# Matmuls of no use on TensorE at both ends of the second row loop of a two-layer metaformer block

## The chip, the cores and the metric

One core of one Trainium2 chip runs the whole program. The metric is the device time of one execution in microseconds (us). The median of 3 runs of the kernel before is 4160.95 us (4159.97 to 4163.74).

## The reference, cut to what matters

```python
# x: (32, 56, 56, 96) f32 = 4 videos of 8 frames
# --- layer 0 ---
xn = _ln_c(x)
# temporal branch: xn @ w_ft, two depthwise 1-d convs over the 8 frames with gelu, gates, the mean over frames,
#                  mod_t = ctx_all_t @ w_ht + b_ht
# spatial branch:  q, ctx, gates = split(xn @ w_f + b_f); two depthwise 2-d convs (3x3, 5x5) with gelu, gates,
#                  gelu(mean over the frame) * gate;   mod = ctx_all @ w_h + b_h
x = x + (q * mod * mod_t) @ w_proj + b_proj
x = x + ffn(_ln_t(x), W1, b1, W2, b2)      # fp8 operands: h = relu(q(x) @ q(W1).T + b1); y = q(h) @ q(W2).T + b2
# --- layer 1 ---
g = depthwise5x5(_ln_c(x)) * alpha + bias
x = x + g * _ln_c(x) + _ln_c(x)
x = x + ffn(_ln_t(x), W1', b1', W2', b2')
```

## The kernel before, in words

Each of the 4 videos passes four stages, one after the other. The unit of the row loops is a pair of image rows of all 8 frames (112 positions, 8 frames, 96 channels); a video has R = 28 such pairs. The unit of the other two stages is a channel (96 of them).

- `rows1(v)`: first norm and projections of video v, beside the second FFN of video v-1.
- `phase_b`: the depthwise convolutions of layer 0 as matmuls with band matrices that come by DMA (helper `band`, L718), channel by channel.
- `rows2(v)`: per pair `n`, modulation and projection, then the first FFN, then the norm of layer 1.
- `phase_g`: the 5x5 convolution of layer 1, again by `band`.

After video 3, `rows1(VIDEOS)` does its second FFN alone.

The order of the work in `rows2` is written by hand, apart for each engine: a function `turn(k, f, c)` lists calls with offsets from `k`, and `turns2(v, 8, 8, turn)` runs k from -8 to R+7 = 35. Calls whose pair lies outside 0 to 27 are left out, so the first turns fill the pipeline and the last ones drain it. Each engine runs its list strictly in order and waits by semaphores (`after(engine, semaphore, value)`).

On TensorE (PE), in the order of a turn: `hid(k-5, 0)` (L544, the FFN's first matmul for half 0 of a pair), `tr_s(k-2, 1)` (L593, transposes of the spatial context), `tr_f(k-5, 1)` (L537, transposes of the FFN's input), `proj(k-3, 0)` (L638), `tr_t(k-2, 0)` (L603, transposes of the temporal context), `proj(k-3, 1)`, `y(k-6, 0)` (L552, the FFN's second matmul), `tr_t(k-2, 1)`, `mod_s(k-2, 0)` (L623), `hid(k-5, 1)`, `mod_t(k-2, 0)` (L632), `tr_f(k-4, 0)`, `tr_s(k-1, 0)`, `y(k-6, 1)`, `mod_s(k-2, 1)`, `mod_t(k-2, 1)`. The last `proj` is in turn 30; turns 31, 32 and 33 hold FFN work alone.

Ahead of `rows2`, PE waits for the end of `phase_b` and makes 8 matmuls of one column for the frame means (L756). The first `mod_s` of a video is preceded by `mean_rows` (L609), 8 matmuls whose results are added to weights by VectorE (DVE, L1180); its semaphore `c_rows` also lets the DMA queue SP begin to load q (L443) for the first pair, since the memory overlaps. ScalarE (ACT) copies what PE has transposed out of PSUM (`sT_c` L837, `tT_c` L843, `xT_f` L798), turns the FFN's hidden values to fp16 and fp8 (L803, L808), and copies y out (L813). DVE multiplies by q and by mod_t (L1069, L1074), adds the residual `c_res` (L1079, semaphore `c_out`), does bias and relu (L1035) and the last additions of the FFN (L1045, L1049), and the statistics (L300). GpSimd (POOL) centres and scales (L318, L322). After the last pair, the norm of layer 1 must be done on all rows before `phase_g` starts.

PE already has `warm(count)` (L641): `count` matmuls of the constant `tmean` with a 512 wide view of the identity, into a PSUM bank whose result nobody reads. It is used in `rows1` of video 0 alone: 12 in turn 3, 2 in each later turn. In the trace each of these f32 matmuls is two passes, so `x24` there stands for 12 calls' worth.

PSUM banks in the row loops: `F_TR` 3, `F_Y` 4, `X` 5, `Y` 6, `Z` 7. `proj(n, 1)` writes bank `X + 1`, which is `Y`, and `c_res(n, 1)` reads it; `mod_t` writes `Y` too.

Of the kernel before, what the change touches and what calls it, by code (L numbers as in the profile page):

```python
# [37 lines left out]
TP = 128  # L38
# [19 lines left out]
def after(eng, sm, value):  # L58

    if value > 0:  # L60
        eng.wait_ge(sm, START + value)
# [18 lines left out]
def metaformer(nc, x, w_f, b_f, w_ft, b_ft, k_sp0, k_sp1, k_t0, k_t1, w_h, b_h, w_ht, b_ht,  # L80
# [15 lines left out]
    def place(name, shape, dt):  # L96
        size = {F32: 4, F16: 2, FP8: 1}[dt]
        for d in shape[1:]:
            size *= d
        t = nc.alloc_sbuf_tensor_at(name, shape, dt, offset=cursor[0])  # L100
        cursor[0] += size + (-size) % 32
        return t
# [11 lines left out]
    ident = place("ident", [TP, TP], F32)  # L114
    ident8 = place("ident8", [POS, POS], FP8)
    tmean = place("tmean", [TP, TP], F32)
# [73 lines left out]
    with ExitStack() as ctx:  # L190
        def sem(name):
            return ctx.enter_context(nc.semaphore(name))

        ps = ctx.enter_context(nc.psum_tensor("ps", [128, 8, 512], F32))
# [9 lines left out]
        F_TR, F_Y, X, Y, Z = 3, 4, 5, 6, 7  # L204
# [44 lines left out]
        c_ms, c_mt, c_qm_done, c_prod_done, c_proj, c_out = (sem(n) for n in ("c_mod_s", "c_mod_t", "c_q_mod_s", "c_product", "c_projected", "c_out"))  # L249
# [24 lines left out]
        R = ROW_PAIRS  # L274
# [66 lines left out]
        def turns2(v, lead, tail, turn):  # L341

            def f(op, r, *h):
                if 0 <= r < R:
                    op(0, R * v + r, *h)

            def c(op, r, *h):
                if 0 <= r < R:
                    op(R * v + r, *h)
            for k in range(-lead, R + tail):  # L350
                turn(k, f, c)
# [166 lines left out]
        def _(pe):  # L518
# [119 lines left out]
                    mm = nc.tensor.matmul(ps[0:POS, X + h, C * j:C * j + C], c_prod[:, at:at + POS], wproj[:], start=True, stop=True)  # L638
                mm.then_inc(c_proj, 1)

            def warm(count):  # L641
                for _ in range(count):
                    nc.tensor.matmul(ps[:, F_TR, 0:4 * TP], tmean[:], ident[:].unsqueeze(1).to_broadcast([TP, 4, TP]), start=True, stop=True)

            def rows1(v):
                if v > 0:
                    after_G(pe, v - 1)
                if v < VIDEOS:
                    after(pe, a_ones, 2 * v + 2)

                def turn(k, f, a):
                    f(y, k, 0)
                    a(s_ctx, k - 1, 0)
                    a(tr_a, k, 0)
                    a(s_ctx, k - 1, 1)
                    f(hid, k + 1, 1)
                    f(tr_f, k + 2, 1)
                    f(y, k, 1)
                    a(tr_a, k, 1)
                    a(t_ctx, k - 1, 0)  # L660
                    a(q, k, 0)
                    a(t_ctx, k - 1, 1)
                    f(hid, k + 2, 0)
                    a(q, k, 1)
                    f(tr_f, k + 3, 0)

                def turn_first(k, f, a):
                    if 3 <= k < R:
                        warm(12 if k == 3 else 2)
                    a(t_ctx, k - 2, 0)  # L670
                    a(tr_a, k - 1, 1)
                    a(t_ctx, k - 2, 1)
                    a(q, k - 1, 0)
                    a(s_ctx, k - 1, 0)
                    a(q, k - 1, 1)
                    a(s_ctx, k - 1, 1)
                    a(tr_a, k, 0)

                def turn_last(k, f, a):
                    f(y, k - 2, 0)  # L680
                    f(hid, k, 0)
                    f(tr_f, k + 1, 0)
                    f(y, k - 2, 1)
                    f(hid, k, 1)
                    f(tr_f, k + 1, 1)
                turns1(v, 8, 8, turn_first if v == 0 else turn_last if v == VIDEOS else turn)

            def rows2(v):

                def turn(k, f, c):  # L690
                    f(hid, k - 5, 0)
                    c(tr_s, k - 2, 1)
                    f(tr_f, k - 5, 1)
                    c(proj, k - 3, 0)
                    c(tr_t, k - 2, 0)
                    c(proj, k - 3, 1)
                    f(y, k - 6, 0)
                    c(tr_t, k - 2, 1)
                    c(mod_s, k - 2, 0)
                    f(hid, k - 5, 1)  # L700
                    c(mod_t, k - 2, 0)
                    f(tr_f, k - 4, 0)
                    c(tr_s, k - 1, 0)
                    f(y, k - 6, 1)
                    c(mod_s, k - 2, 1)
                    c(mod_t, k - 2, 1)
                turns2(v, 8, 8, turn)

            for v in range(VIDEOS):
                rows1(v)  # L710
                after_rows1(pe, v)

                def band(bank, w, rhs):

                    o = ps[0:POS, bank, 0:NS].rearrange("p (t k) -> p t k", t=T)
                    for i, off in enumerate((0, -1, 1)):
                        lo, hi = max(0, -off), R - max(0, off)
                        mm = nc.tensor.matmul(o[:, :, lo:hi], w[:, POS * (1 - off):POS * (2 - off)], rhs(lo + off, hi + off),  # L718
                                              start=(i == 0), stop=(i == 2))
                    return mm  # L720

                def phase_b(k, j, live):
                    n = C * v + k
                    if live(3):
                        b, w = (j + 3) % DEEP, (j + 1) % 2
                        pe.wait_ge(b_wt_in[b], START + 4 * C * v + 4 * (k + 3 - b) + 16)
                        pe.wait_ge(b_tx_in, START + n + 4)
                        pe.wait_ge(b_g1t, START + n + 3)
                        nc.tensor.matmul(ps[:, 0, 0:NT], b_wt[:, b, 0:TP], b_tx[:, w, :],
                                         start=True, stop=True).then_inc(b_t1, 1)  # L730
                        pe.wait_ge(b_w0_in[b], START + 8 * C * v + 8 * (k + 3 - b) + 32)
                        pe.wait_ge(b_sx_in, START + n + 4)
                        pe.wait_ge(b_g1s, START + n + 3)
                        band(1, b_w0[:, b], lambda lo, hi: b_sx[:, w, :, lo:hi]).then_inc(b_s1, 1)
                    if live(2):
                        b, u = (j + 2) % DEEP, j % 2
                        pe.wait_ge(b_g1t, START + n + 3)
                        pe.wait_ge(b_g2t, START + n + 2)
                        nc.tensor.matmul(ps[:, 2, 0:NT], b_wt[:, b, TPITCH:TROW], g1t[:, u, :], start=True, stop=True).then_inc(b_t2, 1)
                        pe.wait_ge(b_w1_in[b], START + 8 * C * v + 8 * (k + 2 - b) + 32)  # L740
                        pe.wait_ge(b_g1s, START + n + 3)
                        if live(0):
                            pe.wait_ge(b_p2s, START + n + 1)
                            pe.wait_ge(b_sum, START + n + 1)
                        band(3 + 2 * u, b_w1[:, b], lambda lo, hi: g1s[:, u, :, lo:hi]).then_inc(b_s2, 1)
                    if live(1):
                        w = (j + 1) % 2
                        pe.wait_ge(b_g2t, START + n + 2)
                        pe.wait_ge(b_p3t, START + n)
                        nc.tensor.matmul(g3t[w], tmean[:], g2t[:, w, :], start=True, stop=True).then_inc(b_tm, 1)  # L750
                channels(pe, C, 3, phase_b)

                after_B(pe, v)

                for t in range(T):
                    mm = nc.tensor.matmul(ps[0:C, F_TR, t:t + 1], sums[:, :, t], ones[:, 0:1], start=True, stop=True)  # L756
                mm.then_inc(c_means, 1)
                after(pe, c_ones, 3 * v + 3)
                rows2(v)
                after_rows2(pe, v)  # L760

                def phase_g(k, j, live):
                    n = C * v + k
                    if live(2):
                        b = (j + 2) % DEEP
                        pe.wait_ge(g_w_in[b], START + 4 * C * v + 4 * (k + 2 - b) + 16)
                        pe.wait_ge(g_x_in, START + n + 3)
                        if live(-2):
                            pe.wait_ge(g_mul, START + n - 1)
                        band(b, b_w0[:, b], lambda lo, hi: g_x[:, b, :, lo:hi]).then_inc(g_mm, 1)  # L770
                channels(pe, C, 2, phase_g)
# [575 lines left out]
```

## Time and profile before

| | us |
|---|---|
| median of 3 runs | 4160.95 (4159.97 to 4163.74) |
| the profiled execution | 4160.61 |
| its span, first to last instruction | 4159.0 |
| PE busy | 3885.2 (93%) |
| DVE busy | 3137.6 (75%) |
| ACT busy | 3098.9 (75%) |
| POOL busy | 2196.9 (53%) |
| mean granted TensorE clock | 0.942 of full |

Busy times are sums over the span. The granted clock is the share of TensorE's full clock that the chip let through: 1.00 is 2.4 GHz and 0.50 is 1.2 GHz. In a timeline row, the number behind `x` counts instructions that were merged into the row; what stands in brackets is the time that the engine was idle before the row, and what released it.

### The profile page before, as it was taken

The numbers are of one execution on the slowest core, as the hardware profiler recorded it, in microseconds if no ns is written. First come the engines' busy times: TensorE is split into PE (matmuls) and PEld (weight loads), VectorE is DVE, ScalarE is ACT, GpSimd is POOL, SyncE is SP. The second block draws the span as 40 slices with busy tenths as digits, with TensorE's granted clock in tenths as the row PEclk, the third lists the DMA queues.
The fourth block names the chain that finished last, engine by engine and source line by source line (L and its number), as shares of the span: only waits on it lengthen the run. The fifth ranks groups of instructions, "written<-read, shape, count | busy, mean of one in ns | idle before, by whom it ended". The sixth has DMA issues, their size and how long they took to land. (4 is left out here: it accounts for less than half of the span.)

```text
span 4159.0 us, 104845 instructions
## 1 busy us (share of the span) xinstructions
PE 3885.2 (93%) x28408; PEld 3389.7 (82%) x28408; DVE 3137.6 (75%) x8872; ACT 3098.9 (75%) x6238; POOL 2196.9 (53%) x2354
## 2 busy tenths in 40 slices
PE   5999999988999999989899999998899999998977
PEld 4779988877778998879678998887777899787955
DVE  2446658978995666997996665897899566699788
ACT  2457759965997776994898775996599777699477
POOL 1125545666654553666664554566655455366665
PEclk9999999988999999989999999998999999998955
DMA  6945538324445552215344554332444555331512
GB/s 187 264 126 140 140 104 215 80 76 108 120 115 135 139 139 76 78 51 130 100 121 124 139 140 105 80 78 74 109 118 117 134 139 139 77 77 51 133 44 57
DMA packets 591959, 475.98 MB, mean 114 GB/s; under 512 B 357450, under 2 KB 570059, under 8 KB 591563
## 3 DMA queue, kind: packets, MB, share of 16 engines
q1 hardware_dynamic: 591658, 472.16, 43.2%
q8 instruction: 166, 2.72, 0.3%
q14 instruction: 135, 1.10, 0.1%
HBM read 392.16 MB, written 125.27 MB: 124 GB/s over the span
## 5 line engine op out<-in xcount | busy, mean ns | idle before, releaser
L718 PE MATMUL ps<-b_sx,b_w 112*112 112x216 f32 (+1 forms) x4608 | 932.0, 352 | 40.0 <-DMA b_w<-band_s 30.2
L718 PEld LDWEIGHTS ps<-b_sx,b_w 112*112 112x112 f32 x4608 | 820.3, 179 | 79.7 <-issue 41.6
L322 POOL TENSOR_TENSOR f_x<-f_xn,st_rstd 112x768 fp8e5<-112x768 f32 x224 | 345.9, 1544 | 646.4 <-DVE st_rstd L314 326.3
L803 ACT ACTIVATE f_h<-ps 128x1344 f16<-128x1344 f32 x448 | 575.2, 1284 | 41.3 <-PE ps L544 35.6
L318 POOL TENSOR_TENSOR f_xn<-spat,stats 112x768 f32<-112x768 f32 x224 | 515.8, 2303 | 167.1 <-DVE stats L300 164.2
L1283 POOL TENSOR_TENSOR p2t<-g2t,second 128x196 f32<-128x196 f32 x384 | 230.5, 600 | 579.7 <-ACT g2t L942 579.1
L718 PE MATMUL ps<-g1s,b_w 112*112 112x216 f32 (+1 forms) x2304 | 488.9, 348 | 0.0
L1155 DVE TENSOR_REDUCE second<-ps 112x224 f32 (+1 forms) x384 | 150.4, 392 | 432.7 <-ACT ps L944 432.7
L808 ACT ACTIVATE f_h<-f_h 128x1344 fp8e5<-128x1344 f16 x336 | 444.6, 1323 | 0.0
L718 PEld LDWEIGHTS ps<-g1s,b_w 112*112 112x112 f32 x2304 | 401.8, 176 | 15.4
L544 PE MATMUL ps<-f_xT,w1q 96*128 96x448 fp8e5 x1344 | 372.6, 390 | 41.5 <-ACT f_h L803 40.8
L552 PE MATMUL ps<-w2q,f_h 128*112 128x96 fp8e5 x5376 | 393.4, 229 | 17.1 <-ACT f_h L808 11.1
L300 DVE BATCH_NORM_STATS2 stats<-spat 112x6 f32<-112x192 f32 x1344 | 386.4, 348 | 9.7 <-POOL f_x L322 7.8
L962 ACT ACTIVATE ps<-ps,cols 112x224 f32<-112x224 f32 x384 | 196.0, 510 | 261.8 <-PE ps L718 261.8
L1035 DVE TENSOR_SCALAR f_h<-f_h,b1q 128x448 f16<-128x448 f16 x1344 | 383.6, 339 | 9.0 <-ACT f_h L803 8.9
L552 PEld LDWEIGHTS ps<-w2q,f_h 128*112 128x112 fp8e5 x5376 | 366.1, 147 | 27.3 <-ACT f_h L808 20.5
L1311 POOL TENSOR_TENSOR b_sx<-second,d_mr 112x224 f32<-112x224 f32 x384 | 294.4, 768 | 142.4 <-DVE ps L1193 141.7
L944 ACT ACTIVATE ps<-ps 112x224 f32<-112x224 f32 x384 | 128.3, 334 | 283.3 <-PE ps L718 283.3
L537 PEld LDWEIGHTS ps<-ident,f_x 112*96 112x96 fp8e5 x1792 | 168.2, 136 | 176.5 <-issue 138.6
L1049 DVE TENSOR_TENSOR spat<-spat,f_y 112x384 f32<-112x384 f32 x448 | 291.7, 652 | 0.3
L322 POOL TENSOR_TENSOR a_x<-a_x,st_rstd 112x768 f32<-112x768 f32 x112 | 166.9, 1490 | 226.7 <-DVE st_rstd L314 226.7
L798 ACT ACTIVATE f_xT<-ps 96x448 fp8e5<-96x448 f32 x448 | 239.7, 535 | 44.3 <-PE ps L537 44.3
(110 smaller groups left out, 9317.7 us busy)
## 6 DMA issues: line engine op xcount, KB each, us to landing
b_w<-band_s SPq DMA_DIRECT2D x1536, 73.5 KB
b_w<-band_s SPq DMA_DIRECT2D x384, 147.0 KB, 2.2
b_wt<-band_t SPq DMA_DIRECT2D x384, 144.0 KB, 2.2
a_x<-in_x_dram SPq DMA_DIRECT2D x112, 336.0 KB, 3.4
q_scratch<-second SPq DMA_DIRECT2D x112, 336.0 KB, 3.6
second<-q_scratch SPq DMA_DIRECT2D x112, 336.0 KB, 3.2
c_x<-in_x_dram SPq DMA_DIRECT2D x224, 168.0 KB, 2.4
out_dram<-spat SPq DMA_DIRECT2D x112, 336.0 KB, 3.2
```

What stands on the lines that cost most here:

```text
L300: op = nc.vector.bn_stats(stats[:, s.slot + n % 2, i, :], src[:, 2 * i:2 * i + 2, :].rearrange("p t c -> p c t"))
L318: nc.gpsimd.tensor_tensor(dst, src, wide(moment(s.slot + n % 2, 1)), ALU.subtract).then_inc(s.centred, 1)
L322: nc.gpsimd.tensor_tensor(dst, src, wide(st_rstd[:, s.slot + n % 2, :]), ALU.mult, **cast).then_inc(s.normed, 1)
L544: mm = nc.tensor.matmul(ps[:, m, 0:HALF], w1q[l][:, 128 * m:128 * m + 128], f_xT[:, half(h)], start=True, stop=True)
L552: mm = nc.tensor.matmul(ps[0:POS, F_Y, C * j:C * j + C], f_h8[:, h, m, POS * j:POS * j + POS], w2q[l][:, m, :], start=(m == 0), stop=(m == ...
L718: mm = nc.tensor.matmul(o[:, :, lo:hi], w[:, POS * (1 - off):POS * (2 - off)], rhs(lo + off, hi + off), start=(i == 0), stop=(i == 2))
L798: nc.scalar.activation(f_xT[:, half(h)], ps[0:C, F_TR, 0:HALF], ACT.Copy, saturate=False).then_inc(sF[l].xT, 1)
L803: nc.scalar.activation(f_h16[:, h], ps[:, 0:HB, 0:HALF], ACT.Copy).then_inc(sF[l].h16, 1)
L808: nc.scalar.activation(f_h8[:, h], f_h16[:, h], ACT.Copy, saturate=False).then_inc(sF[l].h8[h], 1)
L1035: op = nc.vector.tensor_scalar(f_h16[:, h, m, :], f_h16[:, h, m, :], b1q[l][:, m:m + 1], 0.0, ALU.add, ALU.max)
L1049: nc.vector.tensor_tensor(x_half(n, h), x_half(n, h), f_y[:, h], ALU.add).then_inc(sF[l].out, 1)
L1311: nc.gpsimd.tensor_tensor(g_x[:, (j + 3) % DEEP], xn1[:, :, :, bass.ds(k + 3, 1)].rearrange("p t k o -> p t (k o)"), d_mr[:], ALU.subtract ...
```

## The change

`warm` gets a bank as second argument. Six calls' matmuls are put behind the frame means and ahead of `rows2`, and three more ahead of each of turns 31, 32 and 33, behind a wait for the last `c_out` of the video (the bank Y must have been read). All write bank `Y`. This happens for each of the 4 videos: 15 matmuls each, 60 in all.

```diff
-            def warm(count):
+            def warm(count, bank=F_TR):
                 for _ in range(count):
-                    nc.tensor.matmul(ps[:, F_TR, 0:4 * TP], tmean[:], ident[:].unsqueeze(1).to_broadcast([TP, 4, TP]), start=True, stop=True)
+                    nc.tensor.matmul(ps[:, bank, 0:4 * TP], tmean[:], ident[:].unsqueeze(1).to_broadcast([TP, 4, TP]), start=True, stop=True)
...
                 def turn(k, f, c):
+                    if R + 3 <= k < R + 6:
+                        after(pe, c_out, 2 * R * v + 2 * R)
+                        warm(3, Y)
                     f(hid, k - 5, 0)
...
                 mm.then_inc(c_means, 1)
+                warm(6, Y)
                 after(pe, c_ones, 3 * v + 3)
                 rows2(v)
```

PE, where `rows2` begins: the frame means (L756 before, L759 now), then the transposes of the first pair (L593, L603) and `mean_rows` (L609). Before, the first row is followed at once by the second:

```order
 L593 MATMUL ps<-ident,spat 99x112 x8
 L603 MATMUL ps<-ident,second 96x128 x7
```

Now six matmuls stand between them:

```order
+L759 MATMUL ps<-cols,second 96x1 x8
+L643 MATMUL ps<-ident,tmean 128x512 x6
 L593 MATMUL ps<-ident,spat 99x112 x8
 L603 MATMUL ps<-ident,second 96x128 x7
```

Nothing else has moved there; the six stand ahead of everything that PE does for the first pair.

PE, turns 31 to 33 in the changed kernel (L544 is `hid`, L537 `tr_f`, L552 `y`):

```order
765 L643 MATMUL ps<-ident,tmean 128x512 x3
766 L544 MATMUL ps<-f_xT,w1q_60 128x448 x3
767 L537 MATMUL ps<-ident_57,f_x_91 96x112 x4
768 L552 MATMUL ps<-w2q_62,f_h_94 112x96 x12
769 L544 MATMUL ps<-f_xT,w1q_60 128x448 x3
770 L537 MATMUL ps<-ident_57,f_x_91 96x112 x4
771 L552 MATMUL ps<-w2q_62,f_h_94 112x96 x12
772 L643 MATMUL ps<-ident,tmean 128x512 x3
773 L544 MATMUL ps<-f_xT,w1q_60 128x448 x3
777 L552 MATMUL ps<-w2q_62,f_h_94 112x96 x12
778 L643 MATMUL ps<-ident,tmean 128x512 x3
779 L552 MATMUL ps<-w2q_62,f_h_94 112x96 x24
```

Rows 765, 772 and 778 are new; the useful rows keep their order, and each block of three stands ahead of the useful rows of its turn: `hid` of pair 26, `hid` of pair 27, `y` of pair 27.

## Rows read from the trace of the kernel before

**Rows 1.** The page: busy time of PE, and the granted clock in 40 slices.

```profile
PE 3885.2 (93%) x28408; PEld 3389.7 (82%) x28408; DVE 3137.6 (75%) x8872; ACT 3098.9 (75%) x6238; POOL 2196.9 (53%) x2354
...
PEclk9999999988999999989999999998999999998955
```

**Rows 2.** Windows, middle of rows2 of video 0: busy by engine, clock, DMA share.

```profile
620.00:845.00 225.00, 224.83 (x2202) 189.92 (x2201) 207.36 (x619) 213.55 (x341) 128.48 (x91) 1.00 0.54 142
```

**Rows 3.** Timeline of PE where rows2 of video 0 begins.

```profile
592.32 3.00 PE L756 MATMUL ps<-cols,second 112*96 112x1 f32 x16 [2.85 <-DVE second L1174]
595.18 1.05 PE L593 MATMUL ps<-ident,spat 112*99 112x112 f32 x4
596.92 1.07 PE L593 MATMUL ps<-ident,spat 112*99 112x112 f32 x4 [0.69 <-ACT c_sT L837]
...
601.06 2.87 PE L609 MATMUL ps<-wh,second 96*100 96x96 f32 x16
...
608.42 1.70 PE L623 MATMUL ps<-c_sT,c_wh 100*96 100x112 f32 x8
...
611.89 1.02 PE L638 MATMUL ps<-wproj,c_prod 97*112 97x96 f32 x8 [0.33 <-DVE c_prod L1074]
```

**Rows 4.** Windows on the frame means of videos 2 and 3.

```profile
2569.30:2572.20 2.90, 2.89 (x17) 2.90 (x17) 0.00 (x0) 0.00 (x0) 2.41 (x3) 0.59 0.00 0
3558.40:3561.30 2.90, 2.85 (x16) 2.88 (x17) 0.00 (x0) 0.00 (x0) 2.41 (x3) 0.73 0.00 0
```

**Rows 5.** Timeline of PE, rows2 of video 3: its beginning and last matmul group.

```profile
3567.18 2.86 PE L609 MATMUL ps<-wh,second 96*100 96x96 f32 x16
...
3572.30 0.55 PE L593 MATMUL ps<-ident,spat 112*99 112x112 f32 x4
3574.44 0.98 PE L623 MATMUL ps<-c_sT,c_wh 100*96 100x112 f32 x8 [1.59 <-DVE c_prod L1069]
...
3576.89 1.03 PE L638 MATMUL ps<-wproj,c_prod 97*112 97x96 f32 x8 [0.33 <-DVE c_prod L1074]
...
3838.77 1.33 PE L552 MATMUL ps<-w2q,f_h 128*112 128x96 fp8e5 x12 [0.67 <-ACT f_y L813]
```

**Rows 6.** Timeline of PE, the 12 calls of warm in rows1 of video 0.

```profile
63.53 1.70 PE L569 MATMUL ps<-a_xT,wf 97*96 97x448 f32 x2
...
67.25 10.79 PE L643 MATMUL ps<-ident,tmean 128*128 128x512 f32 x24
77.88 1.03 PE L584 MATMUL ps<-wft,a_xB 97*128 97x99 f32 x8
```

**Rows 7.** Windows of 10 us from the first matmul after a long idle time.

```profile
277.20:287.20 10.00, 9.99 (x39) 8.89 (x40) 1.86 (x5) 6.57 (x16) 2.61 (x5) 0.71 0.65 177
...
3850.10:3860.10 10.00, 10.00 (x46) 9.24 (x47) 4.76 (x11) 3.49 (x7) 4.47 (x7) 0.84 0.37 96
```

**Rows 8.** Timeline of PE, drain of rows2 of video 0 and start of phase_g.

```profile
855.79 0.74 PE L544 MATMUL ps<-f_xT,w1q 96*128 96x448 fp8e5 x3 [0.20 <-ACT f_xT L798]
...
859.46 1.01 PE L544 MATMUL ps<-f_xT,w1q 96*128 96x448 fp8e5 x3 [1.26 <-ACT f_h L803]
861.67 0.61 PE L537 MATMUL ps<-ident,f_x 112*96 112x112 fp8e5 x4 [1.20 <-POOL f_x L322]
...
863.19 1.32 PE L544 MATMUL ps<-f_xT,w1q 96*128 96x448 fp8e5 x3
...
868.65 1.33 PE L552 MATMUL ps<-w2q,f_h 128*112 128x96 fp8e5 x12 [0.31 <-ACT f_y L813]
871.77 1.36 PE L552 MATMUL ps<-w2q,f_h 128*112 128x96 fp8e5 x12 [1.79 <-ACT f_h L808]
873.80 1.33 PE L552 MATMUL ps<-w2q,f_h 128*112 128x96 fp8e5 x12 [0.67 <-ACT f_y L813]
885.22 20.01 PE L718 MATMUL ps<-b_sx,b_w 112*112 112x224 f32 x93 [10.09 <-DMA b_w<-band_s]
```

**Rows 9.** Windows, drain of rows2 of video 0.

```profile
860.00:875.00 15.00, 10.20 (x76) 7.47 (x74) 14.56 (x39) 12.48 (x17) 8.13 (x8) 0.50 0.00 1
```

## The prediction

> **What bounds the kernel now.** I read the page first. PE is busy in 93% of the span, and the granted clock is near full nearly everywhere, with dips and a tail at half [rows 1]. So time is bought on PE where it is late, and the question is what the two edges of `rows2` are waiting for. In the middle of `rows2` PE is busy for 224.83 of 225 us at full clock, ACT for 213.55 [rows 2]: there is no slack on PE in which a delay at the start of the loop could be made up. The trace shows this a second way. From the first `proj` to the last `y` of a video takes 873.80 - 611.89 = 261.91 us in video 0 [rows 3, 8] and 3838.77 - 3576.89 = 261.88 us in video 3 [rows 5], though from `mean_rows` to the first `proj` video 3 took 9.71 us and video 0 took 10.83. What is won or lost ahead of the first `proj` stays.
>
> At the start, PE waits 2.85 us for the end of `phase_b`, makes the frame means in 3.00 us, and goes on at 595.18 without a wait [rows 3]. Then four groups of transposes and four copies on ACT follow in turn (the wait of 0.69 us for ACT is one of three), and `mean_rows` starts at 601.06. The clock has already fallen when the frame means end: over them it averages 0.59 and 0.73 in videos 2 and 3, with the other two between [rows 4]. So in all four videos it fell after the frame means had begun, and before the place where the six matmuls now stand.
>
> At the end, the clock is 0.50 from 860 to 875, and PE is busy for 10.20 of those 15 us [rows 9]. Behind the last `y` come 10.09 us of idle time before `phase_g` [rows 8].
>
> **The price of a call.** The 12 calls (24 passes) begin at 67.25 and the next work at 77.88: 10.63 us, of which the first fraction ran at half, so 0.43 to 0.44 us a pass and 0.87 us a call at full clock [rows 6]. At half clock I take twice that, 1.73 us; the nearest row is a 448 wide pair of passes at half, 1.70 us [rows 6].
>
> **The start, step by step.** The six are in PE's queue ahead of all work for the first pair, and PE did not wait there: nothing hides them. At full clock they add 6 x 0.87 = 5.2 us; at half 10.4 us. They begin at half, as shown. How long until dense work brings the clock back? In the five places where PE starts dense work after idling, the mean clock over the first 10 us is 0.71 to 0.84 [rows 7]. That is (1 - 0.71) x 2 x 10 = 5.8 us at half at most and 3.2 us at least. During c us at half, half the work gets done, so the six take 5.2 + c/2 = 6.8 to 8.1 us. I take 7.5.
>
> Against this stand three gains, if the clock then is full:
> - The four transpose groups: 1.05 us at half, 0.55 at full [rows 3, 5], so 3 x 0.5 and about 0.3 for the short last one, 1.8 us. ACT's copies and waits between them stay.
> - `mean_rows`: 2.87 us at half [rows 3]. Eight passes of `mod_s` fall from 1.70 to 0.98 us [rows 3, 5]; by that, 16 passes save about 1.3 us.
> - After it, nearly nothing until the second `mod_s`. From `mean_rows` to there takes 608.42 - 601.06 = 7.36 us at half [rows 3], and 3574.44 - 3567.18 = 7.26 us in video 3, where PE was at full clock again and waited 1.59 us for DVE, which waited for q [rows 5]. The load of q starts behind `mean_rows` and its latency is the same at either clock. From there to the first `proj` it is 3.47 us in video 0 and 2.45 us in video 3 [rows 3, 5]: up to 1.0 us to win, and video 3 has it already.
>
> All three together are 1.8 + 1.3 + 1.0 = 4.1 us, less than even six calls at full clock. And I do not expect all three. Right behind the six, PE again works in small groups with waits of 0.6 to 0.7 us on ACT. Just such a stretch precedes the fall in the drain: between 855.79 and 861.67 PE works in short groups with waits of 1.26 and 1.20 us, and by 860 the clock is at half [rows 8, 9]. I take the transposes as gained (1.8) and of the rest 0.7: start = 7.5 - 2.5 = **+5.0 us per video**, bounds +1.1 (5.2 - 4.1) and +8.1 (no gain).
>
> **The drain.** The wait for `c_out` costs nothing: PE does four groups of FFN work between the last `proj` and the first block. Queued behind each block are the useful groups of the turn.
> - Turn 31: PE had 0.20 us to wait at 855.79, so 2.4 us of the 2.6 us of three calls are delay. ACT's next operations move with it, but 1.20 us at 861.67 was a wait for POOL, which does not depend on this [rows 8]. I expect the delay to be absorbed by there but for 0 to 0.5 us.
> - Turn 32: `hid` of pair 27 at 863.19 has no wait before it [rows 8]. Three calls at full are +2.6 us, three at half +5.2. At full clock the groups of turns 31 and 32 run some 0.5 us shorter each (a `hid` takes 1.32 us at half and 0.74 at full [rows 8]), and small waits take up more, so about 0.7 us is left at 868.65.
> - Turn 33: the wait of 1.79 us ahead of `y` at 871.77 [rows 8] takes in most of 2.6 us; 0.8 is left over, and the two `y` give back 0.5 each.
>
> At full clock that sums to 0 us, give or take 1. If the clock is down when a block comes, each costs 2.6 us more and the gains go: up to +7. The calls are dense work, so after one such block I expect it back. I take **+1.5 us per video**, bounds -1 and +7. `phase_g` gains nothing: PE still idles 10 us before it, and at 885.22 the clock was at half and will be.
>
> Sum: 4 x (5.0 + 1.5) = +26 us on the profiled execution's 4160.61, which lies 0.3 us under the median of the runs: **4187 us**. POOL, DVE and ACT get no instruction more. The tail (`rows1(VIDEOS)`, at half clock [rows 1]) is not touched.
>
> **The rivals.**
> - *The clock holds through both edges.* Then the start is 7.5 - 3.9 = +3.6 and the drain 0: 4 x 3.6 = +14, 4175 us. For it: the rest of the kernel keeps full clock with PE busy [rows 2]. Against it: the short groups with waits, above.
> - *The calls mostly run at half, and the clock falls again at once.* Start +6.7, drain +5: 4 x 11.7 = +47, 4208 us. It needs the clock to fall within the transposes and ahead of the block of turn 32. In the Trainium skill, "TensorE: Matmul & The Clock Gate", Part 4 on the PE-mode transpose says that the full clock does not engage for transposes. By that the transposes behind the six would stay at 1.05 us a group, 1.8 us of gain would go, and the start would be nearer this rival. The trace has transposes at 0.55 us among other work [rows 5], so at least they do not end the full clock there; for a stretch of transposes alone no row has the answer.
> - *Faster.* The clock stays full across the frame means, so the six cost 5.2 and gain 4.1 (+1.1), and in the drain the calls fit into PE's idle time (15 - 10.20 = 4.8 us [rows 9], and what full clock frees) while each of the ten groups there is 0.5 us shorter: up to 4.7 us gained per video. 4 x (1.1 - 4.7) = -14, 4146 us. It decides itself at the frame means: the clock would have to be above 0.95 over them. It fell there four times out of four, and the blocks stand ahead of groups that did not wait.
> - *No difference*, because the delay of the start is made up later in the loop: 4161 us. Against it are rows 2 and the equal 261.9 us.
>
> **How the numbers follow.** Forecast 0.62, clock holds 0.15, mostly half 0.12, faster 0.05, none 0.06. The likeliest gives 4187. Its own bounds (start 3.5 to 6.5, drain 0 to 4) give 4175 to 4203. The range takes in most of the second and reaches the third: 4168 to 4208. About 0.2% (8 us) is what a measurement of this kernel can tell from no change. Faster by more than that 0.05, within it 0.07, slower 0.88.
>
> **What would show it.** In the profile after: 120 more passes of L643, some in each video longer than the rest, those at half clock; the time from the frame means to the first `proj` grows by 4 to 6 us from 19.57 us (611.89 - 592.32); from there to the last `y` it is 262 us plus 0 to 3; the idle time before `phase_g` stays near 10 us and its first matmuls run at half. It would be wrong if the first interval grew by less than 2 us, or if the clock over the frame means were full.

## The result, and the profile after

| | before | after |
|---|---|---|
| median of 5 runs | 4159.97 us (4150.66 to 4163.74) | 4192.76 us (4185.39 to 4204.17) |
| ratio | | 1.0078, 95% interval 1.0057 to 1.0099 |
| the profiled execution, its span | 4160.61, 4159.0 | 4204.17, 4202.6 |
| PE busy | 3885.2 | 3933.0 |
| mean granted clock | 0.942 | 0.949 |

The change costs 33 us, 0.78%. The profiled execution of the changed kernel is the slowest of its five runs, 11 us above the median; where these 11 us lie is shown below. The page (line numbers are 3 to 4 higher in the changed kernel: L718 is L721 now, L756 is L759):

```profile
PE 3933.0 (94%) x28528; PEld 3405.7 (81%) x28528; DVE 3137.8 (75%) x8872; ACT 3097.9 (74%) x6238; POOL 2198.1 (52%) x2354
...
PEclk9999999999999999999899999999899999999955
```

The row of the clock has fewer 8s than before [rows 1]: the clock did rise, and the time rose with it. PE's busy time grew by 47.8 us, for 60 calls that would take 52 us at full clock. The other engines did the same work.

The starts of single matmuls of PE cut a video into stages. Each entry is a difference of two such starts: first matmul of the frame means to first of `proj` (start), first to last matmul of `proj`, last matmul of `proj` to last matmul of `y` (drain), last of `y` to first of `phase_g` (gap), first to last matmul of `phase_g`. (The prediction counted to the start of the last row of `y`, which lies about 1.0 us earlier at half clock and 0.6 us at full.)

| us | start | first to last proj | drain | gap | phase_g |
|---|---|---|---|---|---|
| before, video 0 | 19.57 | 240.56 | 22.39 | 10.38 | 108.88 |
| before, 1 | 19.48 | 240.91 | 22.38 | 10.07 | 109.35 |
| before, 2 | 19.31 | 240.77 | 23.65 | 10.04 | 108.11 |
| before, 3 | 18.43 | 240.55 | 22.37 | 10.29 | 107.83 |
| after, video 0 | 25.31 | 240.56 | 24.87 | 10.29 | 109.30 |
| after, 1 | 25.33 | 240.91 | 26.55 | 10.03 | 108.47 |
| after, 2 | 24.80 | 240.77 | 24.87 | 9.94 | 108.20 |
| after, 3 | 26.17 | 240.57 | 24.90 | 10.28 | 107.87 |

The four starts take 24.8 us more, the four drains 10.4 us more. The middle of the loop repeats to 0.02 us, video by video. The gap and `phase_g` are 0.6 us shorter in sum. Of the 43.6 us between the two spans, 9.0 us are left; they lie ahead of the frame means, in `rows1` and `phase_b` (+0.5, -2.1, +3.8 and +6.8 us by video). The drain of video 2 took 23.65 us before, that of the others 22.4. In the kernels below whose drain is left alone, it takes either 22.4 or 23.7 us in every video but one (22.1); what decides between the two was not found. Against 22.4 the drains of the changed kernel are 2.5 us longer in videos 0, 2 and 3, and 4.2 us in video 1.

Timeline of PE at the start in video 0, to be read against rows 3:

```profile
592.83 3.00 PE L759 MATMUL ps<-cols,second 112*96 112x1 f32 x16 [2.85 <-DVE second L1178]
595.69 7.34 PE L643 MATMUL ps<-ident,tmean 128*128 128x512 f32 x12
602.87 0.55 PE L593 MATMUL ps<-ident,spat 112*99 112x112 f32 x4
604.12 0.63 PE L593 MATMUL ps<-ident,spat 112*99 112x112 f32 x4 [0.69 <-ACT c_sT L841]
605.38 0.64 PE L603 MATMUL ps<-ident,second 128*96 128x128 f32 x4 [0.63 <-ACT c_sT L841]
606.70 0.88 PE L603 MATMUL ps<-ident,second 128*96 128x128 f32 x3 [0.68 <-ACT c_tT L847]
607.37 2.87 PE L609 MATMUL ps<-wh,second 96*100 96x96 f32 x16
...
618.14 1.02 PE L638 MATMUL ps<-wproj,c_prod 97*112 97x96 f32 x8 [0.33 <-DVE c_prod L1078]
```

And windows of the same stretch (PE, PEld, DVE, ACT, POOL busy, then the clock):

```profile
592.80:595.70 2.90, 2.87 (x17) 2.90 (x17) 0.00 (x0) 0.00 (x0) 2.41 (x3) 0.50 0.00 0
595.70:602.90 7.20, 7.20 (x14) 3.15 (x15) 0.00 (x0) 0.18 (x1) 0.00 (x0) 0.73 0.01 2
602.90:606.30 3.40, 1.79 (x13) 1.17 (x11) 0.00 (x0) 1.33 (x3) 0.00 (x0) 1.00 0.00 0
606.70:616.30 9.60, 8.95 (x41) 7.69 (x42) 2.36 (x4) 1.03 (x2) 0.00 (x0) 0.50 0.47 108
```

The clock was at half before the six began. They took 602.87 - 595.69 = 7.18 us, brought it to full, and the first three transpose groups ran at full. PE was busy for 1.79 us of those 3.40. Then the clock fell again, and `mean_rows` took 2.87 us as before. The calls bought 601.06 - 595.18 = 5.88 us [rows 3] against 607.37 - 602.87 = 4.50 us, so 1.38 us, and paid 7.18.

Timeline of PE in the drain of video 0, against rows 8:

```profile
861.68 2.81 PE L643 MATMUL ps<-ident,tmean 128*128 128x512 f32 x6
864.32 0.73 PE L544 MATMUL ps<-f_xT,w1q 96*128 96x448 fp8e5 x3
...
867.34 0.73 PE L544 MATMUL ps<-f_xT,w1q 96*128 96x448 fp8e5 x3 [1.48 <-ACT f_h L807]
...
869.78 4.25 PE L643 MATMUL ps<-ident,tmean 128*128 128x512 f32 x6
873.87 0.73 PE L544 MATMUL ps<-f_xT,w1q 96*128 96x448 fp8e5 x3
...
878.91 2.81 PE L643 MATMUL ps<-ident,tmean 128*128 128x512 f32 x6
881.55 0.77 PE L552 MATMUL ps<-w2q,f_h 128*112 128x96 fp8e5 x12
883.00 0.79 PE L552 MATMUL ps<-w2q,f_h 128*112 128x96 fp8e5 x12 [0.67 <-ACT f_y L817]
893.86 11.38 PE L721 MATMUL ps<-b_sx,b_w 112*112 112x224 f32 x44 [10.07 <-DMA b_w<-band_s]
```

The useful groups behind the blocks now run at full clock, 0.73 for 1.32 us, but the second block ran partly at half: 873.87 - 869.78 = 4.09 us. What it kept waiting is seen on DVE, whose next relu was for the hidden values that stood behind the block:

```profile
876.59 0.83 DVE L1039 TENSOR_SCALAR f_h<-f_h,b1q 128x448 f16<-128x448 f16 x3 [3.58 <-ACT f_h L807]
```

In video 1 the third block came partly at half too (4.34 us), and that drain is the longest, 26.55 us.

### The profile page after: what moved, and what is told of

Same layout as the page of the kernel before. It is cut to its first block, busy times and chain, and to the rows that moved or that the text cites. A ratio compares the mean times of both kernels' runs of the same rounds, so it can differ in the third digit from the quotient of the medians.

```text
span 4202.6 us, 105085 instructions
## 1 busy us (share of the span) xinstructions
PE 3933.0 (94%) x28528; PEld 3405.7 (81%) x28528; DVE 3137.8 (75%) x8872; ACT 3097.9 (74%) x6238; POOL 2198.1 (52%) x2354
## 3 DMA queue, kind: packets, MB, share of 16 engines
q8 instruction: 167, 2.74, 0.3%
## 4 chain that ended last, share of the span: by engine, by line
PE 78%; DVE 10%; ACT 5%; DMA 3%; issue 3%; POOL 1%; SPq 1%; DVEq 0%; ACTq 0%; POOLq 0%
PE ps L721 31%; PE ps L544 5%; PE ps L552 4%; PE ps L623 4%; PE ps L638 4%; PE ps L632 4%; PE ps L732 3%; PE ps L742 3%; PE ps L753 3%; PE ps L643 3%; PE ps L584 3%; PE ps L569 2%; PE ps L593 2%; PE ps L603 2%; DVE stats L300 2%
## 5 line engine op out<-in xcount | busy, mean ns | idle before, releaser
L721 PE MATMUL ps<-b_sx,b_w 112*112 112x216 f32 (+1 forms) x4608 | 930.3, 352 | 39.7 <-DMA b_w<-band_s 30.0
L721 PEld LDWEIGHTS ps<-b_sx,b_w 112*112 112x112 f32 x4608 | 819.3, 179 | 78.7 <-issue 41.6
L322 POOL TENSOR_TENSOR f_x<-f_xn,st_rstd 112x768 fp8e5<-112x768 f32 x224 | 345.0, 1540 | 654.3 <-DVE st_rstd L314 326.3
L318 POOL TENSOR_TENSOR f_xn<-spat,stats 112x768 f32<-112x768 f32 x224 | 516.7, 2306 | 191.8 <-DVE stats L300 189.0
L721 PE MATMUL ps<-g1s,b_w 112*112 112x216 f32 (+1 forms) x2304 | 488.8, 348 | 0.0
L721 PEld LDWEIGHTS ps<-g1s,b_w 112*112 112x112 f32 x2304 | 401.8, 176 | 15.5
L544 PE MATMUL ps<-f_xT,w1q 96*128 96x448 fp8e5 x1344 | 366.8, 385 | 45.0 <-ACT f_h L807 45.0
L552 PE MATMUL ps<-w2q,f_h 128*112 128x96 fp8e5 x5376 | 382.5, 226 | 9.9 <-ACT f_y L817 9.9
L552 PEld LDWEIGHTS ps<-w2q,f_h 128*112 128x112 fp8e5 x5376 | 356.6, 143 | 19.3 <-issue 10.1
L537 PEld LDWEIGHTS ps<-ident,f_x 112*96 112x96 fp8e5 x1792 | 166.9, 135 | 169.5 <-issue 137.2
L1053 DVE TENSOR_TENSOR spat<-spat,f_y 112x384 f32<-112x384 f32 x448 | 303.6, 679 | 0.3
L322 POOL TENSOR_TENSOR a_x<-a_x,st_rstd 112x768 f32<-112x768 f32 x112 | 167.5, 1496 | 226.9 <-DVE st_rstd L314 226.9
```

The costliest lines, as they stand in the source:

```text
L318: nc.gpsimd.tensor_tensor(dst, src, wide(moment(s.slot + n % 2, 1)), ALU.subtract).then_inc(s.centred, 1)
L322: nc.gpsimd.tensor_tensor(dst, src, wide(st_rstd[:, s.slot + n % 2, :]), ALU.mult, **cast).then_inc(s.normed, 1)
L544: mm = nc.tensor.matmul(ps[:, m, 0:HALF], w1q[l][:, 128 * m:128 * m + 128], f_xT[:, half(h)], start=True, stop=True)
L552: mm = nc.tensor.matmul(ps[0:POS, F_Y, C * j:C * j + C], f_h8[:, h, m, POS * j:POS * j + POS], w2q[l][:, m, :], start=(m == 0), stop=(m == ...
L1053: nc.vector.tensor_tensor(x_half(n, h), x_half(n, h), f_y[:, h], ALU.add).then_inc(sF[l].out, 1)
```

## The experiments

Eleven kernels, each timed beside the kernel before on the same chip, each group on another chip. Those of one group share the runs of before: 4165.37 us (the first four), 4153.16 us (the next four), 4155.11 us (the last three). All but the first two are the kernel before with other calls than the change has; none leaves out any work of the reference. Times of stages are from the one profiled execution of each kernel.

**Which part costs?** `start_only` is the change without the blocks of the drain, `drain_only` the change without the six.

start_only:
```diff
-                    if R + 3 <= k < R + 6:
-                        after(pe, c_out, 2 * R * v + 2 * R)
-                        warm(3, Y)
```

> Only the six calls at the start, none in the drain. Theory (the blocks cost what they take on PE's path, less what full clock gives back): from the frame means to the first proj 25 to 26 us instead of 19.2 in each video, the drain as before (22.4 us from the last proj to the last y), so +23 us on 4160: 4183. Rival (the start's delay is mostly made up, and the drain or the clock in the later stages is what costs): under +12.

Measured: 4188.69 us, ratio 1.0052 (1.0033 to 1.0071), about +22 us. The starts take 24.55, 24.51, 24.95 and 25.94 us, the drains are as before (22.1 to 23.7). That is about what the theory said.

drain_only:
```diff
-                warm(6, Y)
```

> Only the three blocks of three in the drain. Theory: from the last proj to the last y 24 to 26.5 us instead of 22.4 in each video, the start as before, +10 us: 4170. Rival of above: +20 or more. If the drain's blocks were hidden at full clock, as the sum of the prediction had it, it would be within 4 us of before.

Measured: 4175.18 us, ratio 1.0025 (1.0011 to 1.0040), about +10 us. The drains take 26.50, 26.36, 24.91 and 26.55 us. The two parts cost 0.52% and 0.25% apart and 0.78% together: each is slower by itself, and they add up. The rival with the start made up later has fallen. The drains fall into two kinds: in video 2 one block ran partly at half (4.34 us), in the others two did (3.6 to 3.8 and 4.34 us), and these drains are 1.4 to 1.6 us longer.

**Does a call at the start cost its whole time?**

```diff
-                warm(6, Y)
+                warm(12, Y)
```
(and no blocks in the drain)

> Twelve calls at the start, none in the drain. Theory: six more calls at full clock and 0.87 us each are +5.2 us a video on top of start_only, +21 us: 4204. Rival (part of the block lies beside other waits, or a longer block keeps the clock up longer and gives back): +10 or less on top of start_only.

Measured: 4206.69 us, ratio 1.0095 (1.0076 to 1.0115), 18 us more than `start_only`. The starts take 28.04, 27.99, 28.28 and 28.40 us. Six more calls are 5.2 us at full clock, and the start grew by 3.2 us on the mean, so 2 us came back. So the starts explain 13 of the 18 us; the intervals of the two ratios, 8 us to either side each, are too wide to tell 13 from 18 or from the theory's 21. Windows and timeline show from where; here the clock was at full through everything after the block:

```profile
594.80:599.80 5.00, 5.00 (x7) 2.20 (x8) 0.00 (x0) 0.18 (x1) 0.00 (x0) 0.50 0.01 3
600.00:607.70 7.70, 7.70 (x19) 3.39 (x18) 0.00 (x0) 0.00 (x0) 0.00 (x0) 1.00 0.00 0
607.70:614.00 6.30, 3.78 (x32) 2.97 (x30) 1.03 (x2) 2.17 (x4) 0.00 (x0) 1.00 0.00 0
```

```profile
594.84 13.04 PE L643 MATMUL ps<-ident,tmean 128*128 128x512 f32 x24
607.72 0.55 PE L593 MATMUL ps<-ident,spat 112*99 112x112 f32 x4
...
611.54 0.53 PE L603 MATMUL ps<-ident,second 128*96 128x128 f32 x3 [0.68 <-ACT c_tT L844]
611.91 1.57 PE L609 MATMUL ps<-wh,second 96*100 96x96 f32 x16
...
617.57 0.98 PE L623 MATMUL ps<-c_sT,c_wh 100*96 100x112 f32 x8 [1.29 <-DVE c_prod L1070]
```

This is the start at full clock that the sum of the gains assumed. Without the block (607.72 - 594.84 = 12.88 us) it takes 28.04 - 12.88 = 15.16 us against 19.57: 4.4 us is all that the clock has to give here (3.9, 3.5 and 3.1 us in videos 1 to 3, reckoned in the same way), and PE waits 1.29 us for DVE in it. The same transposes and waits that preceded the fall in the changed kernel did not bring it down here.

**Do calls help where PE is idle?** The three calls stand ahead of PE's wait for the end of `phase_b`, in bank 1.

```diff
+                warm(3, 1)
                 after_B(pe, v)
```

> Three calls, moved ahead of PE's wait for the end of phase_b, so that they run while PE is idle there (2.85 us, into a bank of phase_b that PE knows to be read); no other calls. Theory: they cost nothing at 0.87 us each. If they hold the clock over the frame means and the first transposes, the frame means to the first proj fall from 19.2 to 16 or 17 us, and the time by 8 to 12 us: 4150. Rival (the frame means and the transposes let the clock fall by themselves): the fall comes a few us later, and the time is within 4 us of before.

Measured: 4164.27 us, ratio 0.9996 (0.9982 to 1.0009): no difference. They were hidden, and held the clock over the frame means:

```profile
593.00:595.90 2.90, 2.86 (x16) 2.89 (x17) 0.00 (x0) 0.00 (x0) 2.41 (x3) 1.00 0.00 0
596.50:609.90 13.40, 10.74 (x49) 8.81 (x49) 2.36 (x4) 2.71 (x5) 0.00 (x0) 0.50 0.34 78
```

But the frame means took 3.00 us at full clock as well (timeline row below), and the clock fell in the first transposes.

```profile
593.04 3.00 PE L757 MATMUL ps<-cols,second 112*96 112x1 f32 x16 [0.29 <-issue]
```

The rival had this right. It also shows that three calls cost nothing where PE would have waited about as long anyway.

**Calls in the waits of the start.** To `hidden_three` come single calls, each where PE waits for ACT, DVE or q:

```diff
                 mm.then_inc(c_trs, 1)
+                if n % R == 0:
+                    warm(1, Y)
...
                 mm.then_inc(c_trt, 1)
+                if n % R == 0 and h == 0:
+                    warm(1, Y)
...
+                warm(1, Y)
                 after(pe, c_wh_ready, 2 * v + 2)
...
                 else:
+                    if n % R == 0:
+                        warm(1)
                     after(pe, c_qm_done, 2 * n + 1)
```

> The three hidden calls of hidden_three, and five single calls, each where PE would wait at the start of rows2: behind the first three groups of transposes, behind mean_rows, and ahead of the second mod_s. A call at full clock (0.87 us) is about as long as the wait it stands in. Theory (place decides, not number; and the fall behind the six calls came from the small groups with waits): the clock is back within the transposes and stays, from the frame means to the first proj it takes 16 to 17.5 us instead of 19.2, 8 to 12 us less in all: 4155. Rival (the frame means let the clock fall anyway and the calls then run at half ahead of the useful work): 20 us or more, and no gain.

Measured: 4139.60 us, ratio 0.9969 (0.9957 to 0.9981), 13 us faster than before. The starts take 17.19, 17.20, 15.63 and 15.61 us. Timeline of PE, video 0:

```profile
595.91 0.61 PE L593 MATMUL ps<-ident,spat 112*99 112x112 f32 x4
596.36 1.66 PE L650 MATMUL ps<-ident,tmean 128*128 128x512 f32 x2
597.81 0.95 PE L593 MATMUL ps<-ident,spat 112*99 112x112 f32 x4
598.55 1.78 PE L650 MATMUL ps<-ident,tmean 128*128 128x512 f32 x2
600.17 0.60 PE L605 MATMUL ps<-ident,second 128*96 128x128 f32 x4
...
601.83 1.57 PE L613 MATMUL ps<-wh,second 96*100 96x96 f32 x16
```

In this video the clock fell at the end of the first transposes, as in `hidden_three`, but PE had hardly a gap any more there; it was back by 600.2, and `mean_rows` ran in 1.57 us. Video 1 is like it. In videos 2 and 3 the clock did not fall at all, which is why these two starts are 1.6 us shorter. Window of video 2, from the frame means to the first `proj`:

```profile
2561.30:2576.90 15.60, 14.55 (x85) 10.22 (x85) 3.60 (x6) 3.15 (x7) 2.41 (x3) 1.00 0.29 67
```

With 8 calls instead of 6, all but a fraction of them inside waits, the start gained 2.8 us a video where the change lost 6.2. So what the six cost is their place and not their number. The five single calls without the three hidden ones were not run, so what each of the two sets gives is not known.

**The same in the drain.** Six single calls, ahead of groups that wait:

```diff
+                    drain = R + 3 <= k < R + 6
+                    if drain:
+                        after(pe, c_out, 2 * R * v + 2 * R)
                     f(hid, k - 5, 0)
...
+                    if k == R + 5:
+                        warm(1, Y)
                     f(y, k - 6, 0)
+                    if drain and k < R + 5:
+                        warm(1, Y)
...
+                    if drain:
+                        warm(1, Y)
                     f(y, k - 6, 1)
```

> Six calls in the drain instead of nine, singly, each ahead of a group that waits for ACT (hid of half 1, y of half 1, and the y of pair 27), none ahead of hid of half 0. Theory (what costs is the place ahead of a group that does not wait): from the last proj to the last y 21 to 22.5 us, against 22.4 before and 25 to 26.5 with the three blocks; the whole within 5 us of before or faster. Rival (each call costs its time on PE wherever it stands): 6 x 0.87 = 5.2 us more, 27 us.

Measured: 4149.38 us, ratio 1.0000 (0.9986 to 1.0013). The drains take 22.81, 22.63, 21.54 and 25.92 us. Place decides again: six calls cost nothing on the whole, where they would cost 21 us if each cost its time, and where nine in blocks cost 10 us. But nothing is won either, and of the drains forecast at 21 to 22.5 us only one came in. In videos 0 and 2 the clock stayed full from end to end of the drain, which took 22.81 and 21.54 us; before, at half for the most part, it takes 22.4 or 23.7. In video 0 PE waited 2.74 us for POOL's `f_x` with the clock at full, where before it was 1.20 us [rows 8]; and in video 3 two single calls came at half clock and took 1.83 us each, ahead of useful groups. So PE's clock is a small part of what the drain takes; the waits there are for ACT and POOL.

**The gap before phase_g.** Here nobody waits for PE:

```diff
                 rows2(v)
+                after(pe, c_out, 2 * R * v + 2 * R)
+                warm(6, Y)
                 after_rows2(pe, v)
+                warm(3, Y)
```

> Six calls behind the last y of rows2 and three more behind the wait for the end of rows2, in the 10 us in which PE waits for phase_g's data; none elsewhere. Theory: nobody waits for PE there, and phase_g starts at full clock: its 96 channels take 107 us instead of 107.8 to 109.4, 1.5 to 2.5 us less a video, 4158. If the last three run at half they end after the data is there and cost up to 2.5 us a video instead.

Measured: 4141.26 us, ratio 0.9976 (0.9965 to 0.9988), 12 us faster by the medians and 10 by the ratio. `phase_g` takes 106.22, 106.22, 106.22 and 106.31 us, where it was 107.8 to 109.4; the gap grew by 0.1 to 0.4 us. Over the four videos that is 9.2 us won and 0.9 lost.

```profile
876.82 7.46 PE L643 MATMUL ps<-ident,tmean 128*128 128x512 f32 x12
884.57 2.81 PE L643 MATMUL ps<-ident,tmean 128*128 128x512 f32 x6 [0.30 <-POOL second L322]
887.22 4.98 PE L718 MATMUL ps<-b_sx,b_w 112*112 112x224 f32 x26
```

**The tail.** It runs at half clock for 198 us, with waits on PE:

```diff
                     f(y, k - 2, 0)
+                    if 0 <= k < R:
+                        warm(1, Y)
                     f(hid, k, 0)
                     f(tr_f, k + 1, 0)
                     f(y, k - 2, 1)
+                    if 0 <= k < R:
+                        warm(1, Y)
                     f(hid, k, 1)
```

> Two single calls per row pair in the tail (rows1 after the last video), ahead of each hid, where PE waits for ACT; none elsewhere. In the tail PE runs at half clock for 198 us. Theory: the calls bring the clock to full, hid leaves the chain with 0.55 us less, and the tail of 201 us gets 5 to 15 us shorter. Rival (the calls run at half at first, PE has 1.7 us of work more in a turn of 6.5 us and is the bound): the tail gets longer, up to 225 us.

Measured: 4163.11 us, ratio 1.0028 (1.0015 to 1.0041). The tail got longer, as the rival said, but not by its cause: the clock did go to full, PE is not the bound, and the tail still took 214.0 us instead of 201.0. Windows of the kernel before and of this one:

```profile
4000.00:4100.00 100.00, 84.76 (x587) 61.66 (x586) 89.90 (x244) 84.52 (x124) 63.77 (x31) 0.50 0.23 56
```

```profile
4000.00:4100.00 100.00, 71.43 (x582) 40.88 (x583) 100.00 (x219) 77.91 (x111) 54.87 (x28) 1.00 0.20 49
```

PE is busy for less, DVE for all of it. The groups of those windows say which work grew, relu, from 327 to 529 ns an instruction, and the bias addition, from 649 to 955 ns (first before, then `tail_two`):

```profile
L1035 DVE TENSOR_SCALAR f_h<-f_h,b1q 128x448 f16<-128x448 f16 x91 | 24.9, 327 | 0.0
...
L1045 DVE TENSOR_TENSOR f_y<-f_y,b2q 112x384 f16<-112x384 f16 x31 | 20.1, 649 | 0.0
```

```profile
L1039 DVE TENSOR_SCALAR f_h<-f_h,b1q 128x448 f16<-128x448 f16 x83 | 39.6, 529 | 0.0
...
L1049 DVE TENSOR_TENSOR f_y<-f_y,b2q 112x384 f16<-112x384 f16 x27 | 25.8, 955 | 0.0
```

In the timeline of `tail_two` operations of POOL lie over the long ones. The second ends at 4026.99, and the relu that began at 4025.58 takes 2.03 us; the relu at 4022.52 takes 0.82:

```profile
4022.29 2.39 POOL L318 TENSOR_TENSOR f_xn<-spat,stats 112x768 f32<-112x768 f32 x1 [2.57 <-DVE stats L300]
4022.52 0.82 DVE L1039 TENSOR_SCALAR f_h<-f_h,b1q 128x448 f16<-128x448 f16 x3
...
4023.37 1.52 DVE L1049 TENSOR_TENSOR f_y<-f_y,b2q 112x384 f16<-112x384 f16 x1
...
4025.47 1.52 POOL L322 TENSOR_TENSOR f_x<-f_xn,st_rstd 112x768 fp8e5<-112x768 f32 x1 [0.79 <-PE ps L537]
...
4025.58 2.03 DVE L1039 TENSOR_SCALAR f_h<-f_h,b1q 128x448 f16<-128x448 f16 x3
```

The instructions of the two windows, taken one by one, show that all the growth of these two lies in instructions under POOL's. Before, all 91 relu take 322 to 333 ns, those under POOL's L318 too, and none lies under L322. In `tail_two` 69 relu take 320 to 331 ns and 14 take 1535 to 1540; the 14 are those that lie under L322. The bias additions take 344 to 353 ns in both kernels where no POOL operation lies over them; under L318 they take about 930 ns before and 1520 in `tail_two`.

**The gains together, and rows1.** `combined` has the calls of `start_between` and `gap_before_g`. `rows1_only` has seven calls in the wait at the start of `rows1`:

```diff
                     after_G(pe, v - 1)
+                    if v < VIDEOS:
+                        warm(7, Y)
```

> The calls of start_between and those of gap_before_g together. Theory: the two gains lie in stages that follow each other and add up, 13 + 12 us: 25 us less than before (ratio 0.994). Rival (a gain in one stage is lost by the next, as the clock or the row loop gives back): no better than either alone.

> Seven calls behind phase_g of videos 0 to 2, in the 6.9 us in which PE waits for POOL at the start of rows1; none elsewhere. Theory (that start runs 17 to 27 us at half clock, PE has waits there, and the spread of the result's runs comes from it): the clock stays full at least for the first groups and 1 to 4 us a video are saved, 3 to 12 us in all. Rival (rows1's start is bound by ACT, DVE and POOL, which PE's clock does not help, as in tail_two): within 4 us of before.

> combined and rows1_only together: 28 to 35 us less than before by the theory, as combined by the rival.

| | median, us | ratio, 95% interval |
|---|---|---|
| combined | 4139.85 | 0.9960 (0.9947 to 0.9973) |
| rows1_only | 4163.08 | 1.0015 (1.0004 to 1.0026) |
| combined_rows1 | 4140.34 | 0.9968 (0.9956 to 0.9980) |

`combined` is 15 us faster than the kernel before by the medians and 17 by the ratio, and so beats both kernels. Its starts take 16.69 to 17.56 us and its `phase_g` 106.2 to 107.6 us, about 15 us less than before over the four videos. The ratios of its two parts come to 23 us together. That it falls short of this is not clear of the noise: its interval reaches to 22 us and also overlaps that of `start_between` alone. Its profile shows less won than apart in `phase_g` of two videos and in the starts of videos 2 and 3, but that execution is the slowest of its six. So whether the two gains add up stays open. The calls in `rows1` bring nothing, if anything a loss, and the theory about them has fallen: in the profile of `rows1_only` the first stretch at half clock in `rows1` of videos 1 to 3 is 7 to 10 us long instead of 17 to 27, and `rows1` still takes 270 to 274 us, as before.

## Why the prediction was right

Forecast 4187 us, range 4168 to 4208, slower with 0.88. Measured 4192.76 us. The cause was the one forecast, and both terms of the sum came out larger than taken, the start by 1.2 us a video and the drain by 1.1. Its steps:

- **What bounds the loop.** Confirmed: between first and last `proj` each video repeats to 0.02 us before and after, and a delay at the start stays to the end of the loop. Not in every kernel, though: in the profiles of `start_twelve`, `hidden_three`, `drain_between`, `gap_before_g` and `rows1_only` video 2 takes 242.7 to 243.8 us there instead of 240.8, and in these five the clock was at half for 4 to 7 us behind the first `proj`.
- **The six calls.** Forecast 6.8 to 8.1 us, 7.5 taken; 7.18 us in video 0, 7.23 and 7.44 in the next two, and 3602.49 - 3594.62 = 7.87 us in video 3. That the clock had fallen before they began held in all four videos.
- **What full clock gives back.** The transposes gave 1.4 us in video 0 (1.8 taken, and 1.7 in video 3, where the fourth group was at full too). `mean_rows` and the piece before the first `proj`, where 0.7 was taken, gave nothing in videos 0 and 1, 0.6 us in video 2, and cost 1.5 in video 3. The clock fell again 3.6 to 4.3 us behind the six, about the last transposes or, in video 3, with `mean_rows`, as the prediction feared. The bound of 4.1 us for all three was good: `start_twelve` has 3.1 to 4.4.
- **The start in sum.** +5.0 forecast; +5.74, +5.85, +5.49 and +7.74 in the profile, 6.2 on the mean, and +5.8 in `start_only`. Video 3 lost more: its start before had been at full clock again 2.8 us behind the start of `mean_rows` (`mean_rows` to first `proj` 9.71 us), and now it took 3617.93 - 3606.68 = 11.25 us. This lies outside the prediction's own 3.5 to 6.5 us.
- **The drain.** This is the term that was mis-sized: +1.5 taken, +2.6 on the mean in the profile (2.48, 4.17, 1.22, 2.53; video 2 had one of the longer drains before), and +3.4 in `drain_only`. Turn 31 went as forecast: counted from the last `proj`, the transposes that stood at 861.67 before come 0.03 us later in video 0, so the first block is absorbed. The step that fails is turn 32, which took its three calls at 2.6 us and left 0.7 us of delay for the `y` at 868.65; the block took 4.09 us, and that `y` comes 3.4 us later. In every video the clock fell shortly before or in a block, the second in videos 0 and 3, the third in video 2, both in video 1, and such a block takes 3.8 to 4.3 us. The clock came back in the block, as forecast. `drain_between` shows moreover that full clock is worth little there.
- **The gap and phase_g.** Right: 9.9 to 10.3 us from the last `y` to `phase_g`, and `phase_g` begins at half clock.
- **The rivals.** "Faster" needed the clock to hold over the frame means. `hidden_three` made it hold there, at no cost, and gained nothing, since it fell right behind them. "The clock holds through both edges" did not happen either; for the start, `start_twelve` is the case nearest to it.
- **The sum.** 4 x (6.2 + 2.6) = 35 us in the profiled execution, against 26 forecast. By the medians it is 33 us. The profiled execution is 11 us over the median, and 9.0 us of its difference from before lie in `rows1` and `phase_b`.
- **The signs.** The 120 passes more, the gap and the half clock at `phase_g` came as written. The start grew by the 4 to 6 us in three videos and by 7.74 in one; first `proj` to last `y` grew by 1.2 to 2.5 us in three videos and by 4.2 in one, where 0 to 3 stood.

The rule of the Trainium skill in "TensorE: Matmul & The Clock Gate", Part 4, that the full clock does not engage for transposes, was weighed in the prediction. The rows are on both sides of it: transposes ran at full clock (0.55 us a group in every kernel here), the clock fell during them in the changed kernel (videos 0 to 2), and it held over 4.2 us of nothing but transposes and waits in `start_twelve`. So transposes do run at full clock here, against the rule as it stands, and it does not say when the fall comes.

**What stays open.** The stage `rows1` with its waits takes between 262 and 279 us from profile to profile, whatever the kernel. In the changed kernel's profile the clock fell a second time there in videos 2 and 3, for 6.8 and 10.2 us, which it had not done before; these are the two videos with +3.8 and +6.8 us. Windows of after, then of before, for `rows1` of video 3, some 20 to 40 us behind the end of `phase_g`:

```profile
3020.00:3029.00 9.00, 7.10 (x66) 5.15 (x66) 9.00 (x23) 8.98 (x17) 5.74 (x4) 1.00 0.44 117
3030.00:3040.00 10.00, 10.00 (x47) 7.58 (x47) 7.01 (x23) 5.00 (x10) 1.80 (x2) 0.50 0.31 84
```

```profile
2993.00:3005.00 12.00, 10.82 (x89) 7.75 (x88) 11.39 (x36) 11.70 (x21) 9.21 (x6) 1.00 0.45 115
```

The calls of the change are not needed for this: `hidden_three`, which has none of them, shows such a second fall in video 1, where its `rows1` is no longer than before. Of videos 1 to 3 `drain_only` and `rows1_only` show it in one, `start_only` and `combined` in two, `start_twelve` in three; the four kernels of the second group and `combined_rows1` in none. What brings it about, and whether it is what makes `rows1` longer, was not tested.

## What to carry to other kernels

Work that only holds the clock up costs its full time, and at half clock twice that, wherever the group behind it would not have waited; first count the most that full clock can give in that stretch (here 3.1 to 4.4 us a start) and compare it with the price of the calls (5.2 us at full, 7.2 to 7.9 as it came). The same calls pay when each fits into a wait that the engine has anyway, or into a gap in which nobody waits for it, and dense work at full clock follows, as before `phase_g`. A stretch at half clock is worth raising only if the engine's own time ends the waits there: the drain and the tail are bound by others.

## What the runs showed of the hardware that was not expected

- The frame means (16 passes of one column) took 3.00 us at half clock and 3.00 us at full, while `mean_rows`, 16 passes of 96 columns, went from 2.87 to 1.57 us. The weight loads beside them tell the same: those of the frame means took 277 ns as a median at either clock (`after`, `hidden_three`) and fill the 3 us, those of `mean_rows` 287 ns at half and 168 at full. The frame means read their weights with a step of 8 elements (`sums[:, :, t]`); whether that or the single column is the reason was not tested.
- A stage grew longer while TensorE's clock went from half to full. In the tail a relu of DVE that began under POOL's L322 took 1.54 us instead of 0.33, and a bias addition under L318 1.52 us instead of 0.93; 201 us became 214 us. A relu under L318 was not slowed. Which part of this is the clock's and which the calls', which also stand ahead of `hid`, was not separated.
- A clock that is back is not there to stay. In the changed kernel 7.2 to 7.9 us of dense calls were followed by its fall after 3.6 to 4.3 us. In `start_twelve` 12.4 to 13.0 us of them were not, with the same work behind; there it fell only once, in video 2, 12 us behind the calls.
